# A graph network's node stage between its two layers: the maximum takes one row from PSUM, every third tile's ReLUs go to VectorE, and lagging steps come later

## What was changed

Each tile's first gathered row gets a semaphore of its own, is copied by ScalarE into a PSUM bank (`other`), and the maximum reads that bank and the second row, into which it writes. VectorE does the bias and ReLU of tiles 2, 5, 8, ... The lagging steps come one or two tiles later, and the two PSUM banks for the transposed `h` become one, which makes room for `other`.

```diff
-    until = s.tiles + 7
+    until = s.tiles + 9
...
-        turned = [ctx.enter_context(nc.psum_tensor(f"between_turned{k}", [P, W, P], F32)) for k in range(2)]
+        turned = ctx.enter_context(nc.psum_tensor("between_turned", [P, W, P], F32))
+        other = ctx.enter_context(nc.psum_tensor("between_other", [P, H], F32))
...
+        def by_vector(tile):
+            return tile % 3 == 2
+        def wait_agg(eng, tile):
+            mine = by_vector(tile)
+            eng.wait_ge(agg_ready[mine], C * sum(by_vector(t) == mine for t in range(tile + 1)))
...
             def merge(tile):
                 t = tile % BATCH
-                dve.wait_ge(landed[t], (tile // BATCH + 1) * 32)
-                dve.tensor_tensor(rows[:, t, 0, :], rows[:, t, 0, :], rows[:, t, 1, :], ALU.max).then_inc(merged, 1)
+                dve.wait_ge(landed[t], (tile // BATCH + 1) * 16)
+                dve.wait_ge(copied, tile + 1)
+                dve.tensor_tensor(rows[:, t, 1, :], rows[:, t, 1, :], other[:], ALU.max).then_inc(merged, 1)
+
+            def rectify(tile):
+                dve.wait_ge(best_turned, tile + 1)
+                reach(dve, y_ready, tile - 1)
+                for c in range(C):
+                    dve.tensor_scalar(agg[:, tile % 2, c, :], best_bank[tile % 2][:, c, :], mem.fc_b[:, c:c + 1], 0.0,
+                                      ALU.add, ALU.max).then_inc(agg_ready[True], 1)
...
             for tile in range(until):
+                if tile < s.tiles and by_vector(tile):
+                    rectify(tile)
                 if tile + 2 < s.tiles:
                     merge(tile + 2)
-                for b, first, size in lagging(tile, 2):
+                for b, first, size in lagging(tile, 3):
                     dve.wait_ge(rooted, b + 1)
...
-                for b, first, size in lagging(tile, 4):
+                for b, first, size in lagging(tile, 5):
                     dve.wait_ge(h_ready, first + size)
...
-                for b, first, size in lagging(tile, 6):
+                for b, first, size in lagging(tile, 8):
                     k = b % 2
                     dve.wait_ge(product_ready, b + 1)
...
+            def copy_first(tile):
+                t = tile % BATCH
+                act.wait_ge(first_landed[t], (tile // BATCH + 1) * 16)
+                reach(act, merged, tile)
+                act.copy(other[:], rows[:, t, 0, :]).then_inc(copied, 1)
...
+            copy_first(0)
+            copy_first(1)
             for tile in range(until):
-                for b, first, size in lagging(tile, 2):
+                for b, first, size in lagging(tile, 3):
                     act.wait_ge(moments_made, first + size)
                     act.activation(root[:, b % 2, 0:size], moments[:, b % 2, 0:size, 1], ACT.Sqrt,
                                    bias=mem.eps[:, 0:1]).then_inc(rooted, 1)
-                if tile < s.tiles:
+                for b, first, size in lagging(tile, 6):
+                    act.wait_ge(h_turned, b + 1)
+                    reach(act, product_ready, b - 1)
+                    act.copy(hT[:, b % 2, 0:size], turned[:, 0:size]).then_inc(hT_ready, 1)
+                if tile + 2 < s.tiles:
+                    copy_first(tile + 2)
+                if tile < s.tiles and not by_vector(tile):
                     act.wait_ge(best_turned, tile + 1)
...
-                for b, first, size in lagging(tile, 2):
+                for b, first, size in lagging(tile, 3):
                     act.wait_ge(shifted, b + 1)
...
                     normalise(b, first, range(size)[0:2])
-                for b, first, size in lagging(tile, 3):
+                for b, first, size in lagging(tile, 4):
                     normalise(b, first, range(size)[2:])
-                for b, first, size in lagging(tile, 4):
-                    act.wait_ge(h_turned, b + 1)
-                    reach(act, product_ready, b - 1)
-                    act.copy(hT[:, b % 2, 0:size], turned[b % 2][:, 0:size]).then_inc(hT_ready, 1)
...
             def turn_best(tile):
                 pe.wait_ge(merged, tile + 1)
-                reach(pe, agg_ready, (tile - 1) * C)
+                if tile >= 2:
+                    wait_agg(pe, tile - 2)
...
-                for b, first, size in lagging(tile, 5):
+                for b, first, size in lagging(tile, 7):
                     pe.wait_ge(hT_ready, b + 1)
...
-                for b, first, size in lagging(tile, 4):
+                for b, first, size in lagging(tile, 5):
                     pe.wait_ge(h_ready, first + size)
-                    reach(pe, hT_ready, b - 1)
+                    reach(pe, hT_ready, b)
```

More of the change, by code:

```diff
@@ L1499, in nodes_between_layers @@
                              "parts_ready"))
-        best_turned, agg_ready, y_ready, y_added = (
-            sem(x) for x in ("best_turned", "agg_ready", "y_ready", "y_added"))
+        copied, best_turned, y_ready, y_added = (
+            sem(x) for x in ("copied", "best_turned", "y_ready", "y_added"))
+        agg_ready = {False: sem("agg_by_scalar"), True: sem("agg_by_vector")}
         measured, moments_made, rooted, inverted, shifted = (
             sem(x) for x in ("measured", "moments_made", "rooted", "inverted", "shifted"))
-        landed = [sem(f"landed{t}") for t in range(BATCH)]
+        landed, first_landed = ([sem(f"{x}{t}") for t in range(BATCH)] for x in ("landed", "first_landed"))
         message_stored, own_stored = ([sem(f"{x}{k}") for k in range(2)] for x in ("message_stored", "own_stored"))
@@ L1527, in _ @@
                                             bass.IndirectOffsetOnAxis(mem.last[n][:, tile:tile + 1], 0)
-                                            ).then_inc(landed[t], 16)
+                                            ).then_inc((first_landed, landed)[n][t], 16)
         @block.vector
@@ L1599, in _ @@
                         act.activation(agg[:, tile % 2, c, :], best_bank[tile % 2][:, c, :], ACT.Relu,
-                                       bias=mem.fc_b[:, c:c + 1]).then_inc(agg_ready, 1)
-                for b, first, size in lagging(tile, 2):
+                                       bias=mem.fc_b[:, c:c + 1]).then_inc(agg_ready[False], 1)
+                for b, first, size in lagging(tile, 3):
                     act.wait_ge(shifted, b + 1)
@@ L1616, in turn_best @@
                 pe.wait_ge(merged, tile + 1)
-                reach(pe, agg_ready, (tile - 1) * C)
+                if tile >= 2:
+                    wait_agg(pe, tile - 2)
                 for c in range(C):
-                    turn = pe.transpose(best_bank[tile % 2][:, c, :], rows[:, tile % BATCH, 0, c * P:(c + 1) * P],
+                    turn = pe.transpose(best_bank[tile % 2][:, c, :], rows[:, tile % BATCH, 1, c * P:(c + 1) * P],
                                         mem.ident)
@@ L1623, in project @@
             def project(tile):
-                pe.wait_ge(agg_ready, (tile + 1) * C)
+                wait_agg(pe, tile)
                 reach(pe, y_added, tile - 1)
@@ L1643, in _ @@
                     mm.then_inc(product_ready, 1)
-                for b, first, size in lagging(tile, 4):
+                for b, first, size in lagging(tile, 5):
                     pe.wait_ge(h_ready, first + size)
-                    reach(pe, hT_ready, b - 1)
+                    reach(pe, hT_ready, b)
                     for t in range(size):
-                        turn = pe.transpose(turned[b % 2][:, t, :], h[:, b % 2, t, :], mem.ident)
+                        turn = pe.transpose(turned[:, t, :], h[:, b % 2, t, :], mem.ident)
                     turn.then_inc(h_turned, 1)
```

## What the kernel has to compute

```python
# layer 0
neighbors_repr = relu(h[dst] @ fc_w + fc_b)
agg = maximum(segment_max(neighbors_repr, src, num_segments=n_nodes), 0.0)
x = x + concatenate([h, agg], axis=1) @ weights_matrix
# start of layer 1
h = maximum(layernorm(x), 0.0)
msg = relu(concatenate([h[src], edge_attr], axis=-1) @ W_msg + b_msg)
...
```

## Where the time went without the edit

| | before |
|---|---|
| median of three runs | 4580.66 us |
| the profiled execution's own time | 4582.45 us |
| span of its profile | 4580.7 us |
| mean granted TensorE clock | 0.915 |
| TensorE busy over the span | 75% |
| VectorE busy over the span | 56% |
| ScalarE busy over the span | 28% |
| GpSimd busy over the span | 71% |
| first and last gather between the layers, start | 2187.9 and 2448.5 us |
| VectorE's maximum into `e_best` in the edge stage, 128x512, one operand in PSUM (L1074) | 747 ns each, 1564 of them |

### Profiler output for the unedited kernel

One profiled execution on the slowest core, in us unless ns is written; L12 is line 12 of the kernel. 1 busy time (PEld: TensorE's weight loads), 2 busy tenths in 40 slices (PEclk: granted clock), 3 DMA queues, 4 the chain that ended last, 5 costly groups with the idle time before them and its releaser, 6 DMA issues. The chain is left out here.

```text
span 4580.7 us, 56005 instructions
## 1 busy us (share of the span) xinstructions
PE 3426.8 (75%) x14280; PEld 2072.5 (45%) x14280; DVE 2565.1 (56%) x5766; ACT 1297.6 (28%) x3466; POOL 3265.1 (71%) x3435
## 2 busy tenths in 40 slices
PE   1299898888999999998676666666666666666755
PEld 0144444444444444444665444444444444444433
DVE  8799988887666666666564333333333333333337
ACT  7232222212222222222464222222222222222224
POOL 0277777777777777776775777777777777777766
PEclk9999999999999999999898888889889888888875
DMA  4177777776777777777785555555555555555544
GB/s 130 57 271 271 275 272 273 273 272 249 265 262 262 262 265 263 264 264 257 210 247 172 163 160 159 161 160 161 158 161 161 159 159 162 159 162 160 157 121 133
DMA packets 377092, 933.12 MB, mean 204 GB/s; under 512 B 87166, under 2 KB 155558, under 8 KB 326728
## 3 DMA queue, kind: packets, MB, share of 16 engines
q1 hardware_dynamic: 199192, 562.76, 34.3%
q0 software_dynamic: 118784, 263.15, 21.5%
q10 hardware_dynamic: 58800, 103.64, 6.2%
HBM read 389.92 MB, written 539.28 MB: 203 GB/s over the span
## 5 line engine op out<-in xcount | busy, mean ns | idle before, releaser
L1024 POOL DMA_INDIRECT e_rows<-h_dram,index x1564 | 1483.1, 948 | 664.0 <-issue 476.3
L1340 POOL DMA_INDIRECT e_rows<-message_dram,index x1548 | 1461.7, 944 | 500.0 <-issue 471.8
L1111 PE MATMUL e_z<-fc_w,e_hT 128*128 128x512 f32 x3128 | 1435.8, 600 | 4.4 <-ACT e_hT L1147 2.7
L1074 DVE SCALAR_TENSOR_TENSOR e_best<-e_best,mask,e_z 128x512 f32<-128x512 f32 x1564 | 1168.1, 747 | 483.6 <-PE e_z L1111 389.0
L1447 DVE SCALAR_TENSOR_TENSOR e_total<-e_total,mask,e_message 128x128 f32<-128x128 f32 x1564 | 544.0, 348 | 1317.9 <-ACT e_message L1417 1267.2
L1387 PE MATMUL e_z<-e_rows,ident_wide 128*128 128x512 f32 x750 | 517.5, 778 | 607.2 <-DMA e_rows<-message_dram,index 606.7
L1111 PEld LDWEIGHTS e_z<-fc_w,e_hT 128*128 128x128 f32 x3128 | 568.2, 193 | 571.6 <-issue 460.8
L1390 PEld LDWEIGHTS e_z<-wm_attr,e_attrT 128*128 128x128 f32 x3128 | 521.3, 237 | 241.6 <-issue 241.6
L1147 ACT COPY e_hT<-e_turned 128x512 f32<-128x512 f32 x391 | 228.7, 585 | 1311.8 <-PE e_turned L1103 1302.0
L1417 ACT ACTIVATE e_message<-e_z 128x512 f32<-128x512 f32 x391 | 227.6, 582 | 1274.3 <-PE e_z L1390 1259.5
L1390 PE MATMUL e_z<-wm_attr,e_attrT 128*128 128x128 f32 x3128 | 517.7, 321 | 0.0
(11 more groups left out here) (184 smaller groups left out, 2391.8 us busy)
## 6 DMA issues: line engine op xcount, KB each, us to landing
best_dram<-e_best SPq DMA_DIRECT2D x391, 1024.0 KB
result_dram<-e_total ACTq DMA_DIRECT2D x391, 256.0 KB
e_attr<-in_edge_attr_dram SPq DMA_DIRECT2D x391, 224.0 KB
side_sync_rows<-message_dram SPq DMA_DIRECT2D x2048, 0.5 KB
e_rows<-h_dram,index POOLq DMA_INDIRECT x1564
e_rows<-message_dram,index POOLq DMA_INDIRECT x1548
e_attr<-in_edge_attr_dram SPq DMA_DIRECT2D x391, 30.0 KB
h_dram<-h SPq DMA_DIRECT2D x14, 448.0 KB
```

The costliest lines, as they stand in the source:

```text
L1024: pool.indirect_dma_start(rows[:, ch, j, :], None, mem.h_dram, bass.IndirectOffsetOnAxis(mem.index[edges.n][:, c + j:c + j + 1], 0)).then_ ...
L1074: dve.scalar_tensor_tensor(best[:, ch, j, :], state, mem.mask[edges.n][:, c + j:c + j + 1], z[j][:], ALU.add, ALU.max).then_inc(scanned, 1)
L1111: pe.matmul(z[j][:], hT[:, k, j, :], mem.fc_w[:], start=True, stop=True).then_inc(z_ready[j], 1)
L1340: pool.indirect_dma_start(rows[:, ch, j, :], None, mem.message_dram, bass.IndirectOffsetOnAxis(mem.index[BY_DST][:, c:c + 1], 0)).then_inc ...
```

## Timing with the edit

New time over old: 1.0079, so slower.

The changed kernel takes 4617.12 us (median of four runs; 4613.35 to 4621.31), against 4580.65 us, now the median of four runs too: a ratio of 1.0079, 95% interval 1.0067 to 1.0091, so 36 us slower. The spans of the two profiled executions differ by 34.4 us, and all of that lies between the layers. From its first gather to the first gather of layer 1 the stage takes 2514.6 - 2190.4 = 324.2 us instead of 2477.6 - 2187.9 = 289.7 us, and a tile, from the start of the first maximum to that of the last, (2492.6 - 2195.1) / 97 = 3.07 us instead of (2453.1 - 2192.6) / 97 = 2.69 us.

What follows compares the result with a forecast made beforehand. GpSimd's gather issues between the layers were taken as the bound: at most 15.5 us gained, less perhaps 3 us kept by h_beta, so about 12 us, giving 4569 us as likeliest, range 4563 to 4588 us.

Steps and rivals of the forecast that it cites:

- GpSimd sets the pace before the change: Between the layers, GpSimd's two gathers a tile, 2.66 us, bound the kernel; unheld issues gain at most 15.5 us, about 12.
- the 3 us that the prediction left for it: Between the layers, gather issues under h_beta, 25 times, stay held and keep perhaps 3 us of the 15.5 us gain.
- The other engines can go at some 2.53 us a tile: Between the layers, the engines besides GpSimd must go at some 2.53 us a tile to collect the gain.
- The prices of the single operations: Per tile between the layers: ScalarE's added copy 0.585 us, VectorE's share of the ReLUs 0.39 us.
- VectorE has 0.95 us a tile to give: VectorE waits 77.5 us for the projection over 82 tiles, so has 0.95 us a tile for its 0.39 us of ReLUs.
- The loop of copy and maximum needs about 2.5 us a tile: Copy, maximum, next copy through one PSUM bank, copy ahead of ScalarE's ReLU: about 2.5 us a tile, little below the pace.
- The later steps remove ScalarE's 38.6 us of waiting for turned h: Moving the batch's lagging steps later should remove ScalarE's 38.6 us of waiting for the transposed h.
- The drain grows by 1 us: The drain of the stage between the layers may grow by 1 us.
- The way to the other side: Copy-maximum loop with lagging operations needs 2.8 us a tile; GpSimd waits for buffers, stage grows 14 us, 4594 us; slower: 0.20.

## Review

### Why the prediction was wrong

The main cause is the order of work in two queues, shown by moving work without taking any away. On VectorE the ReLUs stand at the head of a tile's turn (one pass of the engine's loop), behind the update of the tile before (the addition of its projected product to `x`), and so behind that tile's projection, and behind the batch operations of the turn before. TensorE waits 30.1 us for them in 72 tiles, 1.25 us for each tile that VectorE serves. On ScalarE the new copy of a gathered row stands ahead of the next tile's ReLUs, and it waits for a maximum that stands behind VectorE's ReLUs: so the delay is passed on, and TensorE waits another 32.4 us for ScalarE's ReLUs. Its wait before a projection grew from 0.45 to 0.87 us a tile.

Undoing either link gives back most of the loss. With VectorE's ReLUs moved ahead of the update, and nothing else touched, the kernel takes 4586.3 us instead of 4617.1, and is 0.18% slower than the kernel before instead of 0.79%. With only the copy moved behind ScalarE's ReLUs it takes 4592.3 us, 0.28% slower. Neither link costs the 36 us alone: VectorE's late ReLUs without any copy cost 0.22% to 0.28%, 10 to 13 us, and the copy with all ReLUs on ScalarE 0.12%, 5 us. As an estimate from these times, about half of the loss needs both. In the timeline another operation passes the delay on: the copy of the transposed `h`, which waits for transposes behind a late projection (5.35 us in one turn) and also stands ahead of the next ReLUs. No run moved that copy alone, so its share is not known.

Point by point:

- *GpSimd sets the pace before the change, and an issue is held when it starts under a maximum of two SBUF rows; this is worth some 12 us.* Both hold, the size a little smaller. From 2220 to 2440 us, 33 issues started under the maximum before and took 1.21 us on average, against 0.947 us for issues that nothing held; after, with one row in PSUM, all 35 take 0.94 or 0.95 us, while one under `h_beta` (the batch's addition of `beta`, both operands in SBUF) still takes 1.33 us. The maximum's part is then 33 x 0.26 = 8.6 us in 82 tiles, an estimated 10 us in 98. The mean issue fell by more, from 1027 to 963 ns, 196 x 0.064 = 12.5 us, as fewer issues met `h_beta`: 5 were lengthened under it instead of 20, which had cost 20 x 0.25 = 4.9 us in 82 tiles, more than the 3 us that the prediction left for it. The Trainium skill, "GPSIMD Engine Reference", Key points, says that GpSimd shares its SBUF interfaces with VectorE, with contention from VectorE's instructions that have two SBUF inputs; these rows agree.
- *The other engines can go at some 2.53 us a tile.* This is the step that failed: they go at 3.07. GpSimd then waits 37.6 us for buffers in 220 us, where it waited 0.3, and the shorter issues buy nothing. The prices of the single operations were about right (the copy 0.593 us for 0.585, VectorE's ReLUs 26.7 / 72 = 0.37 us a tile for 0.39); what VectorE's ReLUs wait for in their queue, and what the copy passes on, was left out.
- *VectorE has 0.95 us a tile to give.* It has that much idle time, but not where the ReLUs were put. The idle time comes before the update, while TensorE projects; the ReLUs come after the update. So they lengthened the chain and the idle time stayed, 0.93 us a tile. Put ahead of the update they do use it: VectorE's wait for the projection falls from 66.8 to 36.4 us.
- *The loop of copy and maximum needs about 2.5 us a tile.* The loop was not the limit by itself. With the copy moved behind ScalarE's ReLUs the maximum waits 42.1 us for it instead of 5.8, and the kernel is faster, 4592.3 us. What costs is that the copy, with its 0.59 us and its wait for the bank of up to 1.5 us, delayed the ReLUs behind it in the same queue.
- *The later steps remove ScalarE's 38.6 us of waiting for turned h.* They did not: ScalarE waits 49.0 us in 18 batches, for 38.6 us in 20. The copy of turned `h` now stands near the head of ScalarE's turn and still waits for transposes that follow the projection. Yet the later steps as a whole help, by a wait that the prediction did not name: ScalarE's 47.1 us for the moments (the batch's means and variances) before its square root are gone. With the old lags put back, and the copy of turned `h` at the end of the turn, the kernel takes 4636.3 us and ScalarE waits 41.8 us for the moments.
- *The drain grows by 1 us.* It shrank: from the start of the last maximum to the next stage's first gather it went from 24.5 to 22.0 us.
- *The way to the other side: the loop with the lagging operations needs 2.8 us a tile, 4594 us.* Right in what GpSimd would wait for, and in naming the copy's place ahead of the ReLUs, but too small by 0.27 us a tile and without VectorE's queue. The measured time lies 29 us above the top of the range, 4588 us.

The Trainium skill, "Perfetto Trace Analysis", Optimizing Scalar/DVE Operations, says of work that both engines can do that moving some to ScalarE may make sense where VectorE is saturated. Here the work went the other way and neither was: before, VectorE was busy 164.5 us and ScalarE 161.3 us of the stage's 289.7. So the loss was for the most part one of order, not of load: the same operations in another order gave back 28 of the 36 us.

What stays open: the changed kernel with all ReLUs on ScalarE is still 0.12% slower than before, with TensorE waiting 49.8 us for ScalarE in 220 us, and the one with VectorE's ReLUs ahead of the update 0.18%. Whether that order together with the copy behind ScalarE's ReLUs would come out below the kernel before was not tried.

### What to carry to other kernels

Idle time of an engine can be used only by work that is ready while the engine waits: before moving an operation, look at what stands ahead of it in the new queue and what that waits for. In an engine's queue, put operations that wait for something far away behind those that the next stage needs soon. When a shorter instruction frees the engine that sets the pace, work out the next engine's time per tile as a chain of waits, not as a sum of busy times.

### What was not expected of the hardware

TensorE's granted clock fell with the longer waits. Windows (us, then busy us of PE, PEld, DVE, ACT and POOL with counts, granted clock, DMA share, GB/s) of the whole stage and of 2220 to 2440 us, the kernel before, then after:

```profile
2187.90:2477.60 289.70, 216.86 (x1470) 185.50 (x1470) 164.47 (x496) 161.29 (x540) 202.12 (x196) 0.95 0.76 223
2220.00:2440.00 220.00, 175.03 (x1231) 150.89 (x1232) 135.09 (x411) 133.67 (x450) 169.73 (x166) 1.00 0.84 246
```

```profile
2190.40:2514.50 324.10, 224.30 (x1470) 195.98 (x1470) 199.77 (x624) 180.58 (x510) 188.38 (x196) 0.91 0.67 199
2220.00:2440.00 220.00, 157.96 (x1073) 138.98 (x1074) 144.91 (x455) 130.89 (x371) 144.59 (x151) 0.95 0.74 221
```

In the steady stretch it was 1.00 of full speed before, the upper level of 2.4 GHz throughout, and 0.95 after. There it fell four times to 0.50, the lower level of 1.2 GHz, each time just after a wait of 2.30 us for VectorE's ReLUs; after a fifth such wait, ahead of 2258.9 us, it did not fall. One of the four, after:

```profile
2330.00:2332.00 2.00, 0.31 (x3) 0.07 (x1) 2.00 (x6) 0.00 (x0) 1.39 (x3) 1.00 0.46 135
2332.00:2334.00 2.00, 1.39 (x9) 1.39 (x10) 1.15 (x4) 0.00 (x0) 1.65 (x2) 0.84 0.86 210
2334.00:2336.00 2.00, 1.75 (x9) 1.35 (x7) 1.45 (x7) 1.07 (x3) 0.00 (x0) 0.50 1.09 353
```

The four transposes of `h` at 2333.84 us took 1.06 us, where those at 2320.54 us took 0.60 us. Over the stage TensorE's busy time grew by 7.4 us with the same 1470 instructions, and that of its weight loads, which overlap it in part, by 10.5 us; how much of this lengthened the stage no run separates. The clock is not the main cause: with VectorE's ReLUs ahead of the update, and with the copy behind ScalarE's ReLUs, it is 0.96 from 2220 to 2440 us, nearly as low, and 28 and 23 of the 36 us are back.
